# Column rescaling of a Sinkhorn attention: fewer fresh tiles, four products on GpSimd, potential rows on VectorE

### What is the reference?

```python
q, k, v = (proj(Wq, bq), proj(Wk, bk), proj(Wv, bv))
logits = jnp.einsum('bhqd,bhkd->bhqk', q, k) / jnp.sqrt(jnp.float32(D))

def body(_, la):
    la = la - logsumexp(la, axis=-1, keepdims=True)
    la = la - logsumexp(la, axis=-2, keepdims=True)
    return la
log_alpha = jax.lax.fori_loop(0, N_ITERS, body, logits)
attn = jnp.exp(log_alpha)
out = jnp.einsum('bhqk,bhkd->bhqd', attn, v)
```

### Which lines change?

- An iteration recomputes 2 or 3 tiles in place of 4: groups of 3, 3, 3, 2, 3, 2 tiles, so that all 16 are renewed in 6 iterations and not in 4.
- ScalarE copies the broadcast row scaling from its four PSUM banks into an SBUF tile `ub`.
- GpSimd multiplies the last 4 of the old tiles by `ub`. ScalarE then sums each product, in place, with an Identity that adds a tiny bias.
- VectorE multiplies the other 9 or 10 old tiles as before, but waits for all of `ub`. It also subtracts the four potential rows, at the head of the iteration.
- Ln of the old totals is taken before the row sums arrive, not after Exp.
- The flooring of four tiles at a head's end is gone; lift, floor and the range in which this version is valid are changed. The second version, used where the row sums leave that range, is now a function of its own (`sinkhorn_general`).

```diff
-REFRESH = 4
+REFRESHED = [range(0, 3), range(3, 6), range(6, 9), range(9, 11), range(11, 14), range(14, 16)]
+PERIOD = len(REFRESHED)
+SHARE = 4
...
         def order(u):
-            fresh = [(j, r) for r, j in enumerate(refreshed(u))]
-            old = [(j, None) for j in range(NT) if j not in refreshed(u)]
-            return old[0:3] + fresh[0:1] + old[3:5] + fresh[1:2] + old[5:7] + fresh[2:3] + old[7:9] + fresh[3:4] + old[9:12]
+            fresh = [("fresh", j) for j in fresh_tiles(u)]
+            pool = [("pool", j) for j in pool_tiles(u)]
+            here = [("here", j) for j in range(NT) if j not in fresh_tiles(u) + pool_tiles(u)]
+            return (here[0:2] + fresh[0:1] + here[2:3] + fresh[1:2] + here[3:4] + pool[0:1] + here[4:5] + fresh[2:3]
+                    + here[5:6] + pool[1:2] + here[6:8] + pool[2:3] + here[8:] + pool[3:4])
...
 # ScalarE
             def iteration(i, done, wdone, u):
+                act.wait_ge(w_ready, wdone)
+                act.activation(lntotal[:, group], total[:, (u + 1) % 2, group], ACT.Ln,
+                               scale=1.0 / FAST_LIFT).then_inc(oldtotal_ready, 1)
                 act.wait_ge(rowsum_ready, i + 1)
                 act.activation(lnrow[:, :], banks[:, 7, :], ACT.Ln).then_inc(lnrow_ready, 1)
                 act.wait_ge(lnrow_ready, i + 1)
-                act.activation(qrow[:, :], lnrow[:, :], ACT.Exp, scale=-1.0).then_inc(qrow_ready, 1)
+                act.activation(urow[:, :], lnrow[:, :], ACT.Exp, scale=-1.0).then_inc(urow_ready, 1)
+                for c in range(NC):
+                    act.wait_ge(ubroad_ready, NC * i + c + 1)
+                    act.activation(ub[:, c * CH:(c + 1) * CH], banks[:, c, :], ACT.Copy).then_inc(ub_stored, 1)
...
+                def sum_product(s):
+                    j = pool_tiles(u)[s]
+                    act.wait_ge(product_ready, SHARE * i + s + 1)
+                    act.activation(expo[:, j, :], expo[:, j, :], ACT.Identity, bias=floor[:, :],
+                                   accum_out=total[:, u % 2, j:j + 1]).then_inc(product_summed, 1)
...
                 for lu, (r, j, c) in enumerate(units(u)):
                     act.wait_ge(unit_ready, done + lu + 1)
                     act.activation(expo[:, j, c * CH:(c + 1) * CH], banks[:, 4 + lu % 3, :], ACT.Exp,
                                    bias=expbias[:, j:j + 1], accum_out=parts[:, r, c:c + 1]).then_inc(unit_done, 1)
+                for s in range(SHARE):
+                    sum_product(s)
...
 # VectorE
             def iteration(i, done, u):
-                dve.wait_ge(qbroad_ready, i + 1)
+                dve.wait_ge(lnrow_ready, i + 1)
+                for c in range(NC):
+                    part = qq[32 * c:32 * c + 1, c * CH:(c + 1) * CH]
+                    dve.tensor_tensor(part, part, lnrow[32 * c:32 * c + 1, :], ALU.subtract).then_inc(row_ready, 1)
+                dve.wait_ge(ub_stored, NC * (i + 1))
...
+                    if how == "pool":
+                        dve.wait_ge(product_summed, SHARE * i + pool_tiles(u).index(j) + 1)
...
 # GpSimd
             def iteration(i, u):
-                pool.wait_ge(lnrow_ready, i + 1)
-                for c in range(NC):
-                    part = qq[32 * c:32 * c + 1, c * CH:(c + 1) * CH]
-                    pool.tensor_tensor(part, part, lnrow[32 * c:32 * c + 1, :], ALU.subtract).then_inc(rrow_ready, 1)
-                pool.wait_ge(rrow_ready, NC * (i + 1))
                 pool.wait_ge(oldtotal_ready, i + 1)
                 pool.tensor_tensor(expbias[:, group], expbias[:, group], lntotal[:, group],
                                    ALU.subtract).then_inc(expbias_ready, 1)
+                pool.wait_ge(ub_stored, NC * (i + 1))
+                for j in pool_tiles(u):
+                    pool.tensor_tensor(expo[:, j, :], expo[:, j, :], ub[:, :], ALU.mult).then_inc(product_ready, 1)
```

More of the change, by code:

```diff
@@ L1 @@
-from contextlib import ExitStack, nullcontext
+from contextlib import ExitStack
 import concourse.bass as bass
@@ new lines, in units, with _ @@
+        def units(u):
+            return [(r, j, c) for r, j in enumerate(fresh_tiles(u)) for c in range(NC)]
+        UNITS = [sum(len(units(v)) for v in range(u)) for u in range(PERIOD + 1)]
+        UNITS_PER_HEAD = FAST // PERIOD * UNITS[PERIOD] + UNITS[FAST % PERIOD]
+        VECTOR_SUMS = NT - SHARE
+        block = ctx.enter_context(nc.Block())
+        @block.sync
+        def _(sp):
+            with sp.Fori(0, batches) as b:
+                sp.dma_start(xT[:, :], xn_T[:, bass.ds(b * SEQ, SEQ)]).then_inc(x_loaded, 16)
+                with sp.Fori(0, heads) as h:
+                    n = b * heads + h
+                    cols = bass.ds(h * HD, HD)
+                    head_rows = bass.ds(h * P, P)
+                    sp.dma_start(wq[:, :], Wq[:, head_rows]).then_inc(weights_loaded, 16)
+                    sp.dma_start(wk[:, :], Wk[:, head_rows]).then_inc(weights_loaded, 16)
+                    sp.dma_start(bq_col[:, :], bq[head_rows, :]).then_inc(weights_loaded, 16)
+                    sp.dma_start(bk_col[:, :], bk[head_rows, :]).then_inc(weights_loaded, 16)
+                    sp.dma_start(wv[:, :], Wv[:, cols]).then_inc(weights_loaded, 16)
+                    sp.dma_start(bv_row[:, :], bv[:, cols]).then_inc(weights_loaded, 16)
+                    sp.wait_ge(out_stored, n + 1)
+                    sp.sem_inc(sp_steps, 1)
+                    for half in range(2):
+                        dst = head_out[bass.ds(n, 1), :, :].rearrange(
+                            "o d (k a n) -> a (o d) k n", k=2, a=2)[half]
+                        sp.dma_start(dst, outT[HD * half:HD * half + HD, :, :]).then_inc(out_written, 16)
+                    sp.wait_ge(out_written, 32 * (n + 1))
+                    sp.sem_inc(sp_steps, 1)
+            sp.wait_ge(least_ready, 6 * batches * heads + 1)
+            sp.dma_start(rowsum_floor, least[:, 0:1]).then_inc(floor_loaded, 16)
+            sp.wait_ge(floor_loaded, 16)
@@ new lines, in _, with project, logits, turn_row @@
+        @block.tensor
+        def _(pe):
+            def project(b, n):
+                pe.wait_ge(x_loaded, 16 * (b + 1))
+                pe.wait_ge(weights_loaded, 16 * WLOADS * (n + 1))
+                for c in range(NC):
+                    last = pe.matmul(banks[:, c, :], wq[:, :], xT[:, c * CH:(c + 1) * CH], start=True, stop=True)
+                last.then_inc(q_made, 1)
+                for c in range(NC):
+                    last = pe.matmul(banks[:, NC + c, :], wk[:, :], xT[:, c * CH:(c + 1) * CH], start=True, stop=True)
+                last.then_inc(k_made, 1)
+                pe.wait_ge(q_stored, n + 1)
+                for t in range(NT):
+                    out = banks[:, t // 8, (t % 8) * HD:(t % 8) * HD + HD]
+                    pe.matmul(out, xT[:, t * P:(t + 1) * P], wv[:, :], start=True, stop=False)
+                    last = pe.matmul(out, ones[0:1, :], bv_row[:, :], start=False, stop=True)
+                last.then_inc(v_made, 1)
+            def logits(n, g, left, right):
+                pe.wait_ge(v_stored, n + 1)
+                pe.wait_ge(k_stored, n + 1)
+                for t in range(NT):
+                    if t >= 2:
+                        pe.wait_ge(exp_done, NT * g + t - 1)
+                    for c in range(NC):
+                        last = pe.matmul(banks[:, NC * (t % 2) + c, :], left[:, t * P:(t + 1) * P],
+                                         right[:, c * CH:(c + 1) * CH], start=True, stop=True)
+                    last.then_inc(logits_ready, 1)
+            def turn_row(n):
+                pe.wait_ge(negpot_ready, n + 1)
+                for t in range(NT):
+                    c, k = t // 4, t % 4
+                    last = pe.matmul(banks[32 * c:32 * c + 1, 0, k * P:(k + 1) * P], negpot[:, t:t + 1],
+                                     ident[:, :], start=True, stop=True)
+                last.then_inc(row_made, 1)
+                pe.wait_ge(row_stored, n + 1)
+            def rowsum(j, first, last_one):
+                for c in range(NC):
+                    last = pe.matmul(banks[32 * c:32 * c + 1, 7, :], w[:, j:j + 1],
+                                     expo[:, j, c * CH:(c + 1) * CH], start=first, stop=last_one)
+                return last
+            def fresh_logits(i, done, lu, j, c):
+                if lu < NC:
+                    pe.wait_ge(row_ready, NC * i + c + 1)
+                if lu >= 3:
+                    pe.wait_ge(unit_done, done + lu - 2)
+                pe.matmul(banks[:, 4 + lu % 3, :], kk[:, j * P:(j + 1) * P], qq[:, c * CH:(c + 1) * CH],
+                          start=True, stop=True).then_inc(unit_ready, 1)
+            def iteration(i, done, wdone, u, last_iteration):
+                pe.wait_ge(urow_ready, i + 1)
+                for c in range(NC):
+                    row = slice(32 * c, 32 * c + 1)
```

(240 more changed lines are left out.)

204 lines of the change are left out of this document (84 added, 120 removed).

### Where does the old version spend its time?

One profiled execution on the slowest core, in us unless ns is written; L12 is line 12 of the kernel. 1 busy time (PEld: TensorE's weight loads), 2 busy tenths in 40 slices (PEclk: granted clock), 3 DMA queues, 4 the chain that ended last, 5 costly groups with the idle time before them and its releaser, 6 DMA issues. The chain is left out here.

```text
span 15868.9 us, 181416 instructions
## 1 busy us (share of the span) xinstructions
PE 13622.0 (86%) x61506; PEld 4383.8 (28%) x61506; DVE 11069.9 (70%) x16602; ACT 5639.6 (36%) x12275; POOL 2049.8 (13%) x1807
## 2 busy tenths in 40 slices
PE   6667988989898988989898988989898988989897
PEld 2223222232322222232322222232322222232223
DVE  6776766858586766858586766858586766858584
ACT  2323333333333333433333334333333333333332
POOL 2331110101010110101010110101010110101010
PEclk6667999999999999999899989999999999999997
DMA  0000000000000000000000000000000000000000
GB/s 13 4 4 7 0 2 0 0 2 0 2 0 2 0 2 0 0 2 0 2 0 5 0 2 0 0 2 0 2 0 2 0 2 0 0 2 0 2 0 34
DMA packets 39234, 41.53 MB, mean 3 GB/s; under 512 B 10532, under 2 KB 31534, under 8 KB 37422
## 3 DMA queue, kind: packets, MB, share of 16 engines
q1 hardware_dynamic: 38742, 35.38, 0.7%
HBM read 20.68 MB, written 14.68 MB: 2 GB/s over the span
## 5 line engine op out<-in xcount | busy, mean ns | idle before, releaser
L415 DVE SCALAR_TENSOR_TENSOR f_expo<-f_expo,f_banks 128x2048 f32<-128x2048 f32 x3648 | 8261.2, 2271 | 1291.1 <-PE f_banks L243 1291.0
L235 PE MATMUL f_banks<-f_qq,f_kk 128*128 128x512 f32 x9728 | 5039.5, 646 | 343.4 <-ACT f_expo L338 300.8
L224 PE MATMUL f_banks<-f_expo,f_w 128*1 128x512 f32 x38912 | 4584.9, 596 | 115.9 <-DVE f_w L446 86.9
L338 ACT ACTIVATE f_expo<-f_banks,f_expbias 128x512 f32<-128x512 f32 x4864 | 3326.2, 687 | 3560.1 <-PE f_banks L235 1875.3
L492 POOL TENSOR_TENSOR f_qq<-f_qq,f_lnrow 1x512 f32<-1x512 f32 x1216 | 1534.6, 1262 | 12596.1 <-ACT f_lnrow L328 12527.6
L235 PEld LDWEIGHTS f_banks<-f_qq,f_kk 128*128 128x128 f32 x9728 | 1740.0, 199 | 3677.7 <-ACT f_expo L338 1966.2
L384 DVE TENSOR_REDUCE f_negmax<-f_banks 128x1 f32<-128x2048 f32 x512 | 1173.1, 2291 | 1224.3 <-PE f_banks L205 1224.3
L224 PEld LDWEIGHTS f_banks<-f_expo,f_w 128*1 128x1 f32 x38912 | 800.9, 83 | 3602.0 <-issue 2556.5
L319 ACT ACTIVATE f_expo<-f_banks,f_expbias 128x2048 f32<-128x2048 f32 x512 | 1007.1, 1967 | 1370.0 <-DVE f_expbias L387 1370.0
L328 ACT ACTIVATE f_lnrow<-f_banks 128x512 f32<-128x512 f32 x304 | 181.5, 597 | 2895.8 <-PE f_banks L224 2895.8
L205 PE MATMUL f_banks<-f_qq,f_kk 128*128 128x512 f32 x2048 | 941.3, 614 | 183.6 <-ACT f_expo L319 137.7
(11 more groups left out here) (183 smaller groups left out, 5035.8 us busy)
## 6 DMA issues: line engine op xcount, KB each, us to landing
head_out<-f_outT SPq DMA_DIRECT2D x32, 256.0 KB, 3.2
o_heads_T<-head_out SPq DMA_DIRECT2D x8, 1024.0 KB, 10.3
m_x_tok<-in_x SPq DMA_DIRECT2D x8, 256.0 KB, 2.7
xn_T<-m_xnT SPq DMA_DIRECT2D x8, 256.0 KB, 2.0
partial<-m_fin SPq DMA_DIRECT2D x8, 256.0 KB, 2.3
f_xT<-xn_T SPq DMA_DIRECT2D x2, 1024.0 KB, 5.1
o_base<-partial SPq DMA_DIRECT2D x8, 256.0 KB, 3.4
out<-o_done SPq DMA_DIRECT2D x8, 256.0 KB, 2.3
```

The costliest lines, as they stand in the source:

```text
L224: last = pe.matmul(banks[32 * c:32 * c + 1, 7, :], w[:, j:j + 1], expo[:, j, c * CH:(c + 1) * CH], start=first, stop=last_one)
L235: pe.matmul(banks[:, 4 + lu % 3, :], kk[:, j * P:(j + 1) * P], qq[:, c * CH:(c + 1) * CH], start=True, stop=True).then_inc(unit_ready, 1)
L338: act.activation(expo[:, j, c * CH:(c + 1) * CH], banks[:, 4 + lu % 3, :], ACT.Exp, bias=expbias[:, j:j + 1], accum_out=parts[:, r, c:c + ...
L415: dve.scalar_tensor_tensor(out=expo[:, j, :], in0=expo[:, j, :], scalar=FLOOR, in1=flat(banks, 0, NC), op0=ALU.max, op1=ALU.mult, accum_ou ...
```

### How long did it take before?

| | |
|---|---|
| median of 3 runs | 15869.53 us (15847.06 to 15879.77) |
| the profiled execution | 15870.69 us, span 15868.9 us |
| TensorE busy | 13622.0 us (86%) |
| VectorE busy | 11069.9 us (70%) |
| ScalarE busy | 5639.6 us (36%) |
| GpSimd busy | 2049.8 us (13%) |
| fresh logits, TensorE L235 | 5039.5 us, x9728 |
| row sums, TensorE L224 | 4584.9 us, x38912 |

### What was expected?

VectorE was taken to bound each iteration: 23.7 us of phase, 1.0 for later row sums and 6.3 of turn make 31.0 us, 4.1 less than 35.1; over 304 iterations about 1,250 us, giving 14,620 us, between 14,150 and 15,300.

### What happened to the run time?

Change in run time: -2.5%.

| | before | after |
|---|---|---|
| median of 3 runs | 15869.53 us | 15466.82 us (15464.37 to 15472.31) |
| span of the profiled execution | 15868.9 us | 15462.6 us |
| TensorE busy | 13622.0 us | 12152.0 us |
| VectorE busy | 11069.9 us | 10137.7 us |
| ScalarE busy | 5639.6 us | 7503.0 us |

The ratio is 0.9749, with a 95% interval from 0.9727 to 0.9772: faster, but by 403 us where about 1,250 us were forecast.

The account below looks back on a forecast made before the run.

Parts of the forecast that it names:

- turn: Between iterations, VectorE idles while row sums close, Ln and Exp run and TensorE broadcasts; forecast to grow from 4.4 to 6.3 us.
- VectorE's phase: From VectorE's first product to its last reciprocal in an iteration; forecast at about 23.7 us.
- the allowance: 2.5 us added to VectorE's 21.2 us of passes per iteration, for small operations and waits on the first fresh tiles.
- The prediction's way to a slower kernel: GpSimd products slowed to 6.9 us beside VectorE, iteration about 36.0 us, kernel about 16,140 us; chance of slower 0.11.

### Why was the prediction right in its direction and three times too large in size?

The main cause of the measured outcome: with four of the 16 tiles of an iteration on GpSimd and two or three made anew, VectorE has 9 or 10 passes in place of 12, 1,850 us less in all. A turn 2.8 us longer (about 850 us) and waits for ScalarE that grew from 570 to 1,035 us give some 1,315 us back. Small operations on VectorE (about 90 us) and the first iteration of each head (85 us) take more; that leaves about 360 us, where 403 us were measured. With the products put back on VectorE, and all else as changed, the kernel took 17620.75 us; with only TensorE's order altered, so that the fresh units come before the row sums, the waits fell to 189 us and the kernel to 14606.82 us. That is close to the 14,620 us forecast, but for another kernel than the one forecast.

1. *VectorE bounds the iteration, and loses 2.67 passes on average.* Right for the passes: 2832 in place of 3648, at 2.27 us as before. For 3.5 us of an average iteration, though, VectorE itself waited (point 3).
2. *The turn grows from 4.4 to 6.3 us by ScalarE's copies, and TensorE ends about 1 us later.* Right: the turn took 7.2 us, against 7.3 forecast. Part of it is order: the last three reciprocals come together, at 8011.99, so that three row sums are left behind the last pass (2.76 us on TensorE). The potential rows, moved to VectorE, fit under ScalarE's copies, except in a head's first iteration (point 6).
3. *VectorE needs 2.5 us beside its passes for small operations and waits.* This step failed. It needed 4.7 us on average, 25.9 us from the first pass to the last reciprocal. The iteration before held 35.13 - 27.3 - 4.41 = 3.4 us beside its passes and its turn, waits for fresh tiles among them, and nothing in it showed why this should fall to 2.5 us. After the change small operations took 1.3 us: in the iteration shown, 26.3 us from the first pass to the last reciprocal, less 9 x 2.27 = 20.4 us of passes and 4.6 us of waits. That left 1.2 us for waits, 365 us over 304 iterations, and there were 1,035 us. I had compared ScalarE's busy time of 9.4 us for the fresh exponentials with the time at hand, and GpSimd's end with VectorE's end, and never put the queues in order. ScalarE's last unit ended 14.3 us after the first pass, as TensorE alternates units with row sums, and only then did ScalarE turn to a product that had been ready for almost 10 us. VectorE, in order too, stood still for it. The kernel in which ScalarE took that sum earlier was 405 us faster, the one in which TensorE made the units first 860 us.
4. *Four products on GpSimd end at 20.2 us, the last sum at 22.4 us, inside VectorE's phase.* Right for the products, with a margin: they end at 18.1 us. The last sum ended at 22.3 us, near the forecast by luck, as ScalarE began its sums only at 14.3 us. With 1,561 us of extra work on GpSimd the kernel took only 41 us longer. The Trainium skill, in "GPSIMD Engine Reference", section 3.1, has 4497 ns for an addition of two inputs of 2048 f32 columns. This trace agrees, for a product: 4571 ns.
5. *An iteration before lasts 35.13 us.* One iteration was read for all 304; the mean was 34.59 us. That overstated the gain by about 165 us.
6. *All iterations alike.* Missed: the first of each head took 38.50 us, 5.3 us over the mean of the others, 85 us for 16 heads (see the last section).

The sum nearly closes: 670 us of waits over the allowance, 165 us from the mean before and 85 us from the first iterations are 920 us. About 60 us came back between heads: from a head's last Ln to the next head's first the time fell from 269.7 to 264.7 us, 3.6 us more than an iteration did. That makes 860 us, and the forecast of 14,620 us missed by 847. Of the 5.0 us between heads 3.1 lie in the head's last iteration, where VectorE hardly waits. TensorE's products with the values, of which the last four tiles waited for the flooring, went from 29.4 to 29.0 us from the first to the last, so the flooring that is gone explains little of it.

Not tried: letting VectorE start its first pass while ScalarE still copies. The copies made the way from Ln to the first pass 2.05 us longer (2.52 to 4.57 us); how much of that such a kernel would get back stays open.

### What carries over to other kernels?

Before pricing work moved to another engine, write down each engine's queue in order, with the time at which every operand is ready: a busy share that leaves room says nothing about a result that stands behind a slower producer's work in the same queue. Where one engine feeds two consumers, let it first make what a chain of others waits for, if the put-off work can be caught up with before the end. And take the length of a repeated stage as a mean over all its repetitions, and look at the first one by itself.

### What did the runs show of the hardware that was not expected?

In the first iteration of a head VectorE first judges the row sums and reaches its potential rows about 2 us late. The timeline there, VectorE and then GpSimd:

```profile
7713.35 7.02 DVE L378 TENSOR_TENSOR f_qq<-f_qq,f_lnrow 1x512 f32<-1x512 f32 x4
7720.40 2.29 DVE L392 SCALAR_TENSOR_TENSOR f_expo<-f_expo,f_banks 128x2048 f32<-128x2048 f32 x1
```

```profile
7715.28 14.01 POOL L446 TENSOR_TENSOR f_expo<-f_expo,f_ub 128x2048 f32<-128x2048 f32 x3 [19.80 <-ACT f_ub L297]
```

Four rows of 1 x 512 took 7.02 us, where 2.83 us is usual. The durations of this line (minimum, median, maximum) show that a single one took it all:

```profile
L378 DVE TENSOR_TENSOR f_qq<-f_qq,f_lnrow x1216: 678/682/4887, 1646.7 to 15255.2; 1x512 f32<-1x512 f32 x174
```

Three rows take 2.1 us, so the fourth met GpSimd's first product, begun at 7715.28, and ended at 7720.37, 0.5 us after that had ended. The same happened in all 16 heads. With a short extra product of 1.28 us in front of GpSimd's first, the longest row took 1.647 us in place of 4.887, and the first iterations averaged 35.79 us, not 38.50. The Trainium skill says in "SBUF — State Buffer", section "SBUF: two separate sides", that an operation of VectorE with two SBUF inputs and one of GpSimd that reads SBUF take a shared pair of ports exclusively, whichever starts first, for its whole length. These traces agree: the row of 0.68 us took 4.887 us behind a product of 4.57 us and 1.647 us behind one of 1.28 us. VectorE's passes have one input in SBUF and one in PSUM, and took 2.27 us beside GpSimd as without it. The prediction's way to a slower kernel took 6.9 us for a product, four times the 1.721 us that GpSimd needs for 512 columns in an earlier stage. There it adds beside a VectorE whose scan reads SBUF tiles. Here a product took 4.571 us, and one of 512 columns 1.284 us, so that price did not carry over; whether the addition or its neighbour on VectorE makes it, no run shows.
